# First batch's gates and half of its gated sums moved into the last two attention steps

## The diff under test

The logits of a batch become sixteen products of their own, four columns each, into one bank, and the wide products have 128 columns instead of 132. Batch 0's logits, gates, its four output products and the first pair's gated sums go into steps 14 and 15. There the turned scores are issued two heads at a time, both score products ahead of the diagonal products of the bias, and from the fifth turned tile of step 14 on they rotate through four PSUM banks instead of three. Behind step 15 the orders of VectorE, ScalarE and TensorE are changed: batch 1's outputs are turned into four banks without waiting for one another, one gate for all of batch 1 follows, and the second gated FFN unit, the last gated sums and batch 1's normalisation change places.

```diff
-T_AT = (5, 7, 9, 11)
-O_AT = (10, 11)
+PAIRED = STEPS - 2
+FREE_ST = 16 * PAIRED + 4
...
+        P_BANK = (1, 0, 2, 3, 7, 0, 1, 7)
+        LG_BANK = (0, 6)
+        OUT_T = (0, 1, 0, 1, 0, 4, 5, 7)
...
+            tile = 16 * step + 4 * kt + pos
+            return 3 + tile % 3 if tile < FREE_ST else 2 + (tile - FREE_ST) % 4
...
+            for t in range(QT, NT):
+                o_copy(t)
             gate_exp(1)
-            o_copy(4)
-            o_copy(5)
-            o_copy(6)
-            o_copy(7)
             nx2(0)
-            gate_exp(2)
-            h_tanh(0, 0)
-            h_tanh(0, 1)
-            gate_exp(3)
-            h_tanh(0, 2)
-            h_tanh(0, 3)
+            for f in range(FT):
+                h_tanh(0, f)
...
+            def gate_logits(b):
+
+                g = gate[:, b]
+                lg = bank(LG_BANK[b])[:, 0:4 * QT].rearrange("p (t c) -> p t c", t=QT)
+                dve.wait_ge(sm["lg_mm"], b + 1)
+                link(dve.tensor_tensor(g, lg, rw[:, R_FB:R_FB + 4].unsqueeze(1).broadcast_to([P, QT, 4]), ALU.add))
+                link(dve.tensor_reduce(gate_r[:, b, 0], g, AX.X, ALU.max))
+                dve.tensor_tensor(g, g, gate_r[:, b, 0].unsqueeze(2).broadcast_to([P, QT, 4]), ALU.subtract) \
+                    .then_inc(sm["logits"], 1)
+
+            def gates(b):
+
+                g = gate[:, b]
+                dve.wait_ge(sm["gate_exp"], b + 1)
+                link(dve.tensor_reduce(gate_r[:, b, 1], g, AX.X, ALU.add))
+                link(dve.reciprocal(gate_r[:, b, 1], gate_r[:, b, 1]))
+                link(dve.tensor_tensor(g, g, gate_r[:, b, 1].unsqueeze(2).broadcast_to([P, QT, 4]), ALU.mult))
+
+            def x1_pair(k):
+
                 dve.wait_ge(sm["p_mm"], 2 * (k + 1))
-                first3 = ps[:, b0:b0 + 2, 0:3 * OW].rearrange("p j (i c) -> p j c i", i=3)
-                fourth = bank(b3)[:, 0:2 * OW].rearrange("p (j c) -> p j c", j=2)
-                dve.tensor_reduce(g, first3[:, :, D:OW, :], AX.X, ALU.add)
-                link(dve.tensor_tensor(g3, fourth[:, :, D:OW], rw[:, R_FB:R_FB + 4].unsqueeze(1).broadcast_to([P, 2, 4]),
-                                       ALU.add))
-                link(dve.tensor_tensor(g, g, g3, ALU.add))
-                link(dve.tensor_reduce(gate_r[:, k, 0], g, AX.X, ALU.max))
-                dve.tensor_tensor(g, g, gate_r[:, k, 0].unsqueeze(2).broadcast_to([P, 2, 4]), ALU.subtract) \
-                    .then_inc(sm["logits"], 1)
-
-            def x1_pair(k):
-
-
-                g = gate[:, k]
-                dve.wait_ge(sm["gate_exp"], k + 1)
-                link(dve.tensor_reduce(gate_r[:, k, 1], g, AX.X, ALU.add))
-                link(dve.reciprocal(gate_r[:, k, 1], gate_r[:, k, 1]))
-                link(dve.tensor_tensor(g, g, gate_r[:, k, 1].unsqueeze(2).broadcast_to([P, 2, 4]), ALU.mult))
                 for m in range(8):
                     j, i = m % 2, m // 2
                     t = 2 * k + j
                     if m >= 2:
                         dve.wait_ge(sm["x1_step"], 8 * k + m - 1)
-                    src = bank(OUT_BANKS[k][j])[:, OW * i:OW * i + D] if i < 3 else \
-                        bank(OUT_BANKS[k][2])[:, OW * j:OW * j + D]
-                    dve.scalar_tensor_tensor(x_sb[:, t, :], src, g[:, j, i:i + 1], x_sb[:, t, :], ALU.mult, ALU.add) \
+                    dve.scalar_tensor_tensor(x_sb[:, t, :], bank(P_BANK[t])[:, P * i:P * (i + 1)],
+                                             gate[:, t // QT, t % QT, i:i + 1], x_sb[:, t, :], ALU.mult, ALU.add) \
                         .then_inc(sm["x1_step"], 1)
...
-            for n in range(STEPS):
+            for n in range(STEPS - 2):
                 step_max(n)
+            o_take(0)
+            o_take(1)
+            o_inv(STEPS - 2)
+            o_norm(STEPS - 2, (STEPS - 1) % 2, (STEPS - 1) // 2)
+            o_take(2)
+            o_take(3)
+            gate_logits(0)
+            gates(0)
+            o_inv(STEPS - 1)
+            o_norm(STEPS - 1, STEPS % 2, STEPS // 2)
+            x1_pair(0)
+            early_stats2(0)
...
-            gate_logits(0)
-            x1_pair(0)
-            gate_logits(1)
             o_inv(STEPS)
             o_norm(STEPS, 1, B * NG)
-            early_stats2(0)
             x1_pair(1)
             stats2(0)
+            gate_logits(1)
             xh2(0)
-            gate_logits(2)
+            gates(1)
             x1_pair(2)
             early_stats2(1)
             ffn(0, 0)
+            x1_pair(3)
+            stats2(1)
             ffn(0, 1)
-            gate_logits(3)
-            x1_pair(3)
+            xh2(1)
             ffn(0, 2)
-            stats2(1)
             ffn(0, 3)
-            xh2(1)
...
+                if tile == FREE_ST:
+                    pe.wait_ge(sm["s_max"], 16 * STEPS)
                 if tile >= 3:
-                    pe.wait_ge(sm["st_free"], tile - 2)
+                    pe.wait_ge(sm["st_free"], tile - (2 if tile <= FREE_ST else 3))
...
+            def out_logits(b):
+
+                pe.wait_ge(sm["oT_sb"], QT * (b + 1))
+                for t in range(QT):
+                    for i in range(4):
+                        ins = pe.matmul(bank(LG_BANK[b])[:, 4 * t:4 * (t + 1)], oT_sb[:, t, i, :], wop[:, b, i, D:D + 4],
+                                        start=i == 0, stop=i == 3)
+                ins.then_inc(sm["lg_mm"], 1)
+
             def out_product(t):
 
-                k, j = t // 2, t % 2
-                pe.wait_ge(sm["oT_sb"], (QT, QT, NT, NT)[k])
-                if k == 0:
-                    pe.wait_ge(sm["o_norm"], STEPS)
-                elif k >= 2:
-                    pe.wait_ge(sm["x1_step"], 8 if k == 2 else 24)
-                    pe.wait_ge(sm["o_evac"], STEPS + 1)
+                if t == 1:
+                    pe.wait_ge(sm["logits"], 1)
+                elif 2 <= t < 4:
+                    pe.wait_ge(sm["st_free"], 16 * STEPS - 5 + t)
+                elif t == 6:
+                    pe.wait_ge(sm["nx2"], 1)
+                elif t == 7:
+                    pe.wait_ge(sm["x1_step"], 24)
                 for i in range(4):
-                    bk, c = (OUT_BANKS[k][j], OW * i) if i < 3 else (OUT_BANKS[k][2], OW * j)
-                    ins = pe.matmul(bank(bk)[:, c:c + OW], oT_sb[:, t % QT, i, :], wop[:, t // QT, i, :],
+                    ins = pe.matmul(bank(P_BANK[t])[:, P * i:P * (i + 1)], oT_sb[:, t % QT, i, :], wop[:, t // QT, i, 0:D],
                                     start=True, stop=True)
...
+            def turned_pair(n, kt, j):
+
+                t = (n, kt + 1) if kt < QT - 1 else (n + 1, 0)
+                if t[0] == STEPS:
+                    return
+                if kt == QT - 1:
+                    pe.wait_ge(m_done[t[0] % 4][j // 2], 32 * (t[0] // 4 + 1))
+                score_t(*t, HEADS[j])
+                score_t(*t, HEADS[j + 1])
+                for f in range(2):
+                    score_t_diag(*t, HEADS[j], f)
+                    score_t_diag(*t, HEADS[j + 1], f)
...
+            def last_steps():
+
+                n = STEPS - 2
+                for kt in range(QT):
+                    turned_pair(n, kt, 0)
+                    weighted_behind(n, kt)
+                    turned_pair(n, kt, 2)
+                    if kt == 0:
+                        max_t(n + 1)
+                    if kt == 2:
+                        o_back(n)
+                    out_t(kt)
+                n = STEPS - 1
+                for kt in range(QT):
+                    turned_pair(n, kt, 0)
+                    weighted_behind(n, kt)
+                    turned_pair(n, kt, 2)
+                    if kt == 0:
+                        out_logits(0)
+                    if kt == 1:
+                        out_product(0)
+                    if kt == 2:
+                        o_back(n)
+                        out_product(1)
+                out_product(2)
+                weighted(n, QT - 1)
+                out_product(3)
+
+            for n in range(STEPS - 2):
                 step(n)
-            weighted(STEPS - 1, QT - 1)
+            last_steps()
...
             def xT2(b):
-                pe.wait_ge(sm["oT_sb"], NT)
-                transposes((5, 0)[b], xh, sm["xT2"], sm["xh2_ready"], QT * b)
+                pe.wait_ge(sm["x1_step"], (8, 32)[b])
+                transposes(1, xh, sm["xT2"], sm["xh2_ready"], QT * b)
...
             pe.wait_ge(sm["wc_in"], 16)
-            for t in range(2, QT):
-                out_product(t)
-
-            pe.wait_ge(sm["x1_step"], 8)
+            pe.wait_ge(sm["o_norm"], STEPS)
             pe.wait_ge(sm["o_evac"], STEPS + 1)
             for q in range(QT):
                 ins = pe.transpose(bank(7)[:, P * q:P * (q + 1)], oev[:, P * q:P * (q + 1)], ident)
             ins.then_inc(sm["ot_ready"], 1)
+            keep_warm(6, 4)
             for t in range(QT, NT):
                 out_t(t)
-            pe.wait_ge(sm["oT_sb"], NT)
```

(113 more changed lines are left out.)

## The program it belongs to

```python
o1 = _mha(nx, grid_wq, grid_wk, grid_wv, grid_wo, gb)   # o2, o3: neighbours; o4: no bias
gate = softmax(concatenate([o1, o2, o3, o4], -1) @ fus_wg + fus_bg, axis=-1)
fused = (gate[..., 0:1] * o1 + gate[..., 1:2] * o2 + gate[..., 2:3] * o3 + gate[..., 3:4] * o4) @ fus_wo
x = x + g_m[:, None, :] * fused
nx2 = _ln(x, ln2_g, ln2_b) * (1 + sc_f[:, None, :]) + sh_f[:, None, :]
ffn = silu(nx2 @ ffn_w1) * (nx2 @ ffn_w3) @ ffn_w2
x = x + g_f[:, None, :] * ffn
# second layer: layernorm, q/k/v, q softmax per head, k softmax over tokens,
# ctx = k^T v, y = q ctx, layernorm, silu, product, x + cond * h
```

## Baseline

| | us |
|---|---|
| median of 3 runs | 294.95 (294.14 to 295.06) |
| profiled execution's own time | 292.6 |
| its span | 290.7 |
| PE busy | 269.4 (93%) |
| DVE busy | 235.6 (81%) |
| ACT busy | 191.7 (66%) |
| one gated FFN unit on DVE (L896 and L900) | 0.68 and 0.69 |
| layer-norm factors on POOL (L327 and L328) | 0.23 and 1.04 |
| a weighted sum's group of eight products (L1179) | 1.06 |

### Its profile

The page is one execution under the profiler, slowest core; times in us unless marked ns, Lnnn a source line. Parts: engine busy times, 40 slices in busy tenths (PEclk is TensorE's granted clock), DMA queues, the critical chain, the costliest instruction groups (busy, mean ns, idle before and its releaser), DMA issues.

```text
span 290.7 us, 5987 instructions
## 1 busy us (share of the span) xinstructions
PE 269.4 (93%) x2220; PEld 133.2 (46%) x2221; DVE 235.6 (81%) x527; ACT 191.7 (66%) x375; POOL 95.3 (33%) x148
## 2 busy tenths in 40 slices
PE   8879998989999999999998999999999799998984
PEld 4446754533333333433332333423425666666863
DVE  3776798689999999999999999999212969887683
ACT  2576434868889878988887988888794321124522
POOL 5134111009679112123632763446300010304130
PEclk9999999799999999999999999999999999999999
DMA  7996983822202201110210110200000000000002
GB/s 242 236 291 196 367 240 92 250 100 57 56 2 59 58 13 47 55 37 22 58 55 3 58 39 21 56 2 4 2 0 2 0 0 3 0 1 2 0 0 76
DMA packets 17945, 20.38 MB, mean 70 GB/s; under 512 B 1942, under 2 KB 16858, under 8 KB 17502
## 3 DMA queue, kind: packets, MB, share of 16 engines
q1 hardware_dynamic: 17916, 19.99, 23.1%
HBM read 10.88 MB, written 6.82 MB: 61 GB/s over the span
## 4 chain that ended last, share of the span: by engine, by line
PE 55%; DVE 30%; ACT 5%; SPq 4%; issue 3%; DMA 2%; POOL 0%; DVEq 0%; ACTq 0%
DVE mneg L749 20%; PE ps L1179 14%; PE ps L1134 11%; PE ps L1085 6%; PE ps L1156 3%; SPq L284 3%; PE ps L1328 2%; DVE x_sb L854 2%; PE ps L1092 2%; PE ps L1034 2%; DMA stk<-mrow 2%; PE ps L1068 2%; PE ps L1339 2%; PE ps L1191 2%; PE ps L1269 1%
## 5 line engine op out<-in xcount | busy, mean ns | idle before, releaser
L749 DVE TENSOR_REDUCE mneg<-ps 128x1 f32<-128x512 f32 x256 | 159.4, 679 | 14.0 <-PE ps L1144 11.8
L570 ACT ACTIVATE parts<-ps 128x512 f32<-128x512 f32 x256 | 134.0, 591 | 25.5 <-PE ps L1156 12.1
L1156 PE MATMUL ps<-stk 63*128 63x512 bf16 x256 | 84.0, 388 | 1.7 <-ACT parts L570 0.7
L1134 PE MATMUL ps<-stk 60*128 60x512 bf16 x256 | 80.5, 387 | 4.7 <-DVE mneg L749 2.7
L1179 PE MATMUL ps<-parts,vb 128*32 128x512 f32 x512 | 68.0, 604 | 0.2 <-ACT oev L561 0.2
L1134 PEld LDWEIGHTS ps<-stk 60*128 60x128 bf16 x256 | 20.0, 93 | 70.3 <-DVE mneg L749 49.1
L363 POOL CAST mprt<-mneg 128x16 bf16<-128x16 f32 x16 | 3.4, 211 | 96.7 <-DVE mneg L749 71.5
L1166 PE MATMUL ps<-cb 64*128 64x64 bf16 (+1 forms) x256 | 29.4, 198 | 0.0
L1144 PE MATMUL ps<-cb 64*128 64x64 bf16 (+1 forms) x256 | 28.5, 198 | 0.0
L1156 PEld LDWEIGHTS ps<-stk 63*128 63x128 bf16 x256 | 21.2, 93 | 13.0 <-ACT parts L570 7.5
L1144 PEld LDWEIGHTS ps<-cb 64*128 64x128 bf16 x256 | 21.2, 97 | 10.9 <-issue 0.7
(11 more groups left out here) (162 smaller groups left out, 367.4 us busy)
## 6 DMA issues: line engine op xcount, KB each, us to landing
kv<-kv SPq DMA_DIRECT2D x2, 896.0 KB
stk<-qk_gk SPq DMA_DIRECT2D x16, 96.0 KB, 2.3
stk<-qk_gq SPq DMA_DIRECT2D x16, 96.0 KB, 2.3
stk<-qk_sk SPq DMA_DIRECT2D x16, 96.0 KB, 2.2
stk<-qk_sq SPq DMA_DIRECT2D x16, 96.0 KB, 2.2
stk<-mrow SPq DMA_DIRECT2D x64, 3.0 KB
wc<-pk_c SPq DMA_DIRECT2D x1, 1024.0 KB, 6.0
qk_gk<-parts SPq DMA_DIRECT2D x2, 384.0 KB, 3.9
```

The source lines that it names most:

```text
L570: act.activation(a_buf[:, (4 * n + kt) % A_BUFS, h, :], bank(st_bank(n, kt, pos)), ACT.Exp) \
L749: dve.tensor_reduce(mneg[:, step % 2, r:r + 1], bank(s_bank(step, r)), AX.X, ALU.max, negate=True) \
L1134: ins = pe.matmul(dst, stk[at:at + MROW, u, 1, pair, P * q:P * (q + 1)], stk[at:at + MROW, u, 0, pair, :], start=True, stop=u % 2 == 1)
L1156: ins = pe.matmul(bank(st_bank(step, kt, pos)), stk[at:at + MROW + PARTS, u, 0, pair, P * kt:P * (kt + 1)], stk[at:at + MROW + PARTS, u, 1 ...
```

## Forecast, written ahead of the run

TensorE was taken to bound the changed stretch, steps 14 and 15. Terms of 2 us (last sums' copy later) and 3.7 us (behind it) made 5.7 us, less some 2 us for overstated waits: 298.6 us, range 294.3 to 301.8.

## Measured

New time over old: 1.0243, so slower.

The changed kernel takes 303.07 us (median; 299.47 to 304.10), the kernel before 294.81 us in the same comparison: a ratio of 1.0243, interval 1.0151 to 1.0335. It is slower by 8.3 us, outside the predicted range of 294.3 to 301.8 us. The profiled execution took 303.45 us, its span 301.7 us. Medians here are over all executions, while ratios leave out two slow ones (over 1.5% above the fastest of their kernel), one of the changed kernel (304.10 us) and, further on, one of the kernel with a quarter of the logits and the old order (294.59 us).

What follows compares the result with a forecast made beforehand.

Steps and rivals of the forecast that it cites:

- The direction: Whole kernel: slower by over 0.3%, chance 0.68; within 0.3% 0.12; faster by over 0.3% 0.20.
- I had priced a group at 3.6 us: TensorE, per batch: sixteen small float32 logit products, two passes each, about 0.12 us a pass of two columns; about 3.6 us.
- lengthens the tail: Behind the last sums' copy: with the changed order the last gated unit ends up to 3.7 us later relative to it.
- where I had 31: Batch 0's residual addition, behind batch 1's first FFN product, starts 31 us after the last sums' copy instead of 25.7.
- 2.5 us back in the stream: Steps 14 and 15: paired turned scores and fourth bank give back some 2.5 us, 1 of it in step 14.
- The failed step: End of the sum: 5.7 us in all, less some 2 us because a hand-laid schedule was expected to overstate waits.
- The discount: Taken off the 5.7 us total: some 2 us for overstated waits, giving 298.6 us.
- the sum of my terms: Last sums' copy some 2 us later, last gated unit up to 3.7 us later relative to it; 5.7 us in all.
- My strongest counter-case: Pairs and fourth bank hide added products; VectorE's 5 us relief shortens batch 1's normalisation chain by 2 us: 293 us; faster 0.20.

## Review

### Why the prediction was wrong

The direction was right and the size was not: I forecast 298.6 us in a range up to 301.8, and it is 303.07. Two words are used below. The stream is TensorE's work in steps 14 and 15, from the last split of the row maxima on POOL to the copy of the last weighted sums; the tail runs from that copy to the end of the last gated FFN unit.

**The main cause is the logits as products of their own, on TensorE, which bounds both places where they stand.** With four logit products a batch instead of sixteen (the parts of three attentions left out of the gate) and all else as changed, the kernel took 294.81 us instead of 303.07. That is 8.3 us less, as much as the change had cost (ratio to the kernel before 1.0009, interval 0.9977 to 1.0041). That the two agree so closely is partly chance: this kernel still pays for the new order of the FFN and for a quarter of the logits, and the rest of the change gives about as much back. The logits cost time in two ways.

*Length.* A group is 32 passes and 3.7 us, twice, and both groups lie in full on the chain that ended last. I had priced a group at 3.6 us from twelve passes of two columns; that step was right. The weight loads fill it: 32 loads take 3.65 us, 114 ns each. With products of 128 columns in the same places the loads again took 3.65 us and the group 3.84, so width was nearly free. "TensorE: Matmul & The Clock Gate" of the Trainium skill, section "LDWEIGHTS (loading the stationary operand)", gives the columns of the stationary tile over 1.2 as the ns of a load, which makes an estimate of 107 ns for 128. The trace is near it. Where the clock did not fall behind the split, and with the old order, going from a quarter of the logits to all of them took the stretch from the split to the end from 84.79 to 89.69 us: 4.9 us.

*The clock.* This term was missing. In all three traces with all logits in passes of 4 columns the granted clock fell to 0.50, 1.2 GHz, at a logit group. In the changed kernel it fell once, 0.9 us behind the second group, for 3.4 us. With the old order of the FFN, and with the fourth bank twelve tiles later, it fell behind the first group for 3.4 us and again from inside the second group on for about 7 us. TensorE was busy without a gap ahead of the falls, by the profile. With 128 columns, of the same count and nearly the same length, it did not fall there in two of two traces. All executions on record point the same way: their mean granted clock was 0.972 to 0.989 in the twelve of the three kernels with 4 columns, and 0.983 to 0.999 in the eighteen of the two kernels with 128.

In time, 128 columns took the kernel with the old order from 301.05 to 296.10 us, 5.0 us less and clear of noise (ratios to the kernel before 1.0218, 1.0144 to 1.0292, and 1.0053, 1.0016 to 1.0090). With the new order it went from 303.07 to 299.82 us; that 3.3 us is not clear of noise by itself, since the intervals overlap. From the split to the end the traces give 1.2 us where the clock had fallen once (94.26 to 93.05) and 4.8 us where it had fallen twice (94.46 to 89.69). "TensorE: Matmul & The Clock Gate" of the Trainium skill, section "Part 1: The HAM clock gate (the 'warmup' mystery)", ties the clock to how busy TensorE has recently been, with the same two levels. The trace agrees on the levels, but busy time as the profile counts it did not tell the falls apart; the width of the passes did.

**The new order behind step 15.** I said that putting the second gated unit behind the last gated sums, and batch 0's last FFN product behind batch 1's first, lengthens the tail. That was right: it costs 3.1 us from the first FFN product to the end of the last gated unit (26.34 against 23.25 us), the same with a quarter of the logits and with wide ones, and 3.4 us to the end with wide ones. By medians it is 3.7 us (299.82 against 296.10). The fourth FFN product waits 1.96 us for its bank and the seventh 1.77 us, and batch 0's residual addition falls 31.20 us behind the last copy, where I had 31. Against the kernel before, which took 24.34 us for the same stretch, the loss is 2.0 us: with the old order the rest of the change would have won 1.1 us there.

**What the rest gives back.** With a quarter of the logits and the old order the stretch behind the last split takes 84.79 us, 2.9 less than before the change. So the early gates and the pairs are worth something, but less than they are charged. I had counted on 2.5 us back in the stream. There it is 1.9: 3.7 for logits and 1.1 for one output product went in, and the last sums' copy came 2.9 us later. In step 14 the pairs and the fourth bank won 0.75 us between two copies of sums (11.19 us before, 10.44 after) and lost 0.8 to a wait of TensorE for the last row maximum, which frees the fourth bank. Starting that bank twelve tiles later won back only 0.5 us.

**The failed step.** I put the stream 2 us and the tail up to 3.7 us longer, 5.7 us together, and then took 2 us off, because a hand-laid schedule overstates waits; the clock was in no term. The discount failed. In the kernel with 128-column logits, which is the change without the falls behind the split, the stream came out 3.0 us longer and the tail 2.7 us, 5.7 us together, and the stretch from the split to the end 5.4 us (93.05 against 87.65). That the sum of my terms fits is partly luck: the stream was 1 us too low and the tail 1 us too high. The terms without the discount would have given 300.7, inside my range, and that kernel took 299.82. The clock's falls are the second part that was missing: with one of them in its trace the changed kernel had 2.9 us in the stream and 4.0 in the tail.

My strongest counter-case, that the pairs and VectorE's relief hide the added products, did not come about. VectorE's relief was real, 45.1 us of work behind the last copy instead of the 50.0 before, but in the new order VectorE stands waiting for TensorE, 2.3 us ahead of the last gated sums and 4.1 ahead of batch 0's residual addition.

**The steps from kernel to kernel.** By medians: 3.3 us for the clock (303.07 to 299.82), 3.7 for the order (299.82 to 296.10), 4.1 for three quarters of the logits' length (296.10 to 291.97), less 2.7 that the rest gives (294.65 to 291.97). The traces, from the split to the end, have 1.2, 3.4, 4.9 and 2.9. Each step starts where the last one ends, so that they add up to the whole (8.4, and 6.6 in the traces) proves nothing; each stands on its own pair. The 291.97 is of four times over 5 us and is the weakest.

**What stays open.** Behind the split the traces show 6.6 us. In the changed kernel's trace another 4.4 us lie ahead of it, in code that the change does not touch, with a fall of the clock at 10 us that the trace before lacks; so about 1.7 of the 8.3 us of the medians are not placed. The first 200 us are the same code in the six experiments too: the mark stood at 204.8 to 207.2 us in the four with all logits, which all had that early fall, and at 202.9 and 203.8 in the two with a quarter, which had not. Yet with 128 columns and the old order the profiled execution, early fall included, had a mean clock of 0.988, and nine of that kernel's twelve had 0.992 to 0.999, so the fall seems to come in some executions and not in others. The kernel before spread over 292.5 to 296.5 us in its own executions. What brings the early fall was not tried. No width between 4 and 128 columns was tried either, nor the early gates with the logits left as four extra columns of the output products.

### What to carry to other kernels

A product of a few columns costs TensorE as much as one of 128 when the tile that is loaded changes every time: as four extra columns of products that run anyway the logits were nearly free (eight passes of 132 columns 1.17 us, of 128 columns 1.16 us), as products of their own they were 7.4 us on the bounding engine. Before taking work off an engine's tail, price what it puts on the engine that bounds that tail, and keep the order of the engines' queues apart as a second experiment: here it alone was worth 3 us. With the old order and 128-column logits the changed kernel came within 0.5% of the one before (296.10 us, ratio 1.0053). If a worked-out sum is discounted for caution, the discount needs a row of its own.

### What was not expected of the hardware

TensorE's clock fell from 2.4 to 1.2 GHz while the engine was busy without a gap by the profile, at five of six groups of 32 passes of 4 columns (three traces), and at none of four groups of 32 passes of 128 columns in the same places and of nearly the same length (3.84 against 3.73 us, two traces). The work nobody reads made the kernel with the old order 5.0 us faster (301.05 to 296.10 us); with the new order the medians differ by 3.3 us (303.07 to 299.82), which is within the spread of those runs.
